# One stage for the tables and scores of a graph attention layer

### Which function is being tuned?

```python
def _L0_gnn_ref(h, src, dst, W_lin, b_lin, W_gat, attn_l, attn_r, gat_bias):
    h = h @ W_lin + b_lin
    h_in = h
    feat = (h @ W_gat).reshape(N, NUM_HEADS, OUT_DIM)
    el = jnp.sum(feat * attn_l, axis=-1)
    er = jnp.sum(feat * attn_r, axis=-1)
    e = jax.nn.leaky_relu(el[src] + er[dst], 0.2)
    m = jax.ops.segment_max(e, dst, num_segments=N)
    e = jnp.exp(e - m[dst])
    s = jax.ops.segment_sum(e, dst, num_segments=N)
    a = e / s[dst]
    msg = feat[src] * a[:, :, None]
    out = jax.ops.segment_sum(msg, dst, num_segments=N)
    ...
    return h_in + out

x = x + _L0_gnn_ref(_layernorm(x, axis=-1), src, dst, ...)
x = x + _L0_ffn_ref(_layernorm(x, axis=-1)[None], ...)[0]
x = x + _L1_gnn_ref(_layernorm(x, axis=-1), edge_index, ...)   # sums by src
x = x + _L1_ffn_ref(_layernorm(x, axis=-1)[None], ...)[0]
```

### What does the change do?

One function, front, takes the place of gat_tables, edge_tables and gat_scores, without a barrier between them. The statistics of x and the count of src come first; then one loop over 25 computes the places of a bucket and takes one tile's products out of the banks. ScalarE does the normalization and the copies of the weights. The bias of the linear part is added by a matmul of one row. The count of dst and both tables follow behind the loop, and two of the four matmuls per table are left out or done ahead. el and er lie side by side. The attention vectors come as one laid-out array instead of 16 small loads. In setup the edge loads are split into 112 and 15 partitions, and x comes over ScalarE's queue; its landing is waited for in front. 12 chunks are sent in the first stage and 14 in slice_attention.

```diff
+EVEN = EFULL - EFULL % 16
...
-SENT_BY_SCORES, SENT_BY_SLICES, SENT_BY_MESSAGES = (0, 10), (10, 26), (26, EC // SEND)
+SENT_BY_SCORES, SENT_BY_SLICES, SENT_BY_MESSAGES = (0, 12), (12, 26), (26, EC // SEND)
...
-                    sp.dma_start(dst[0:EFULL, :], src[0:EFULL * EC].rearrange("(p j) -> p j", j=EC)).then_inc(loaded, 16)
+                    for a, b in ((0, EVEN), (EVEN, EFULL)):
+                        sp.dma_start(dst[a:b, :], src[a * EC:b * EC].rearrange("(p j) -> p j", j=EC)).then_inc(loaded, 16)
                     sp.dma_start(dst[EFULL:EFULL + 1, 0:EREST], row(src[EFULL * EC:E])).then_inc(loaded, 16)

                 sp.dma_start(following[0:EFULL, :], t["dst_following"]).then_inc(loaded, 16)
-                sp.wait_ge(x_filled, 1)
-                sp.dma_start(k.xs[:, 0:(NT - 1) * D].rearrange("p (i d) -> p i d", d=D),
-                             t["x"][0:(NT - 1) * P, :].rearrange("(i p) d -> p i d", p=P)).then_inc(pads_stored, 16)
-                sp.dma_start(k.xs[0:TAIL, (NT - 1) * D:NT * D], t["x"][(NT - 1) * P:N, :]).then_inc(pads_stored, 16)
-
                 sp.wait_ge(pads_made, 5)
...
                 sp.dma_start(t["rec_src"][EP:ER, :], pad2[:]).then_inc(pads_stored, 16)
-                sp.wait_ge(pads_stored, 64)
+                sp.wait_ge(pads_stored, 32)
+
+            @block.scalar
+            def _(act):
+                act.wait_ge(x_filled, 1)
+                nc.scalar.dma_start(k.xs[:, 0:(NT - 1) * D].rearrange("p (i d) -> p i d", d=D),
+                                    t["x"][0:(NT - 1) * P, :].rearrange("(i p) d -> p i d", p=P)).then_inc(k.x_loaded, 16)
+                nc.scalar.dma_start(k.xs[0:TAIL, (NT - 1) * D:NT * D], t["x"][(NT - 1) * P:N, :]).then_inc(k.x_loaded, 16)
...
-                dve.wait_ge(loaded, 80)
+                dve.wait_ge(loaded, 112)
...
-def edge_tables(k, sb, sem):
...
-def gat_tables(k):
...
-def gat_scores(k):
...
+def front(k):

...
+            @block.sync
+            def _(sp):
+                load_weights(k, sp, loaded, [
+                    (w_gat[:], chunks(t["w_gat"])), (w_lin_t[:], chunks(t["w_lin_t"])),
+                    (b_col[:], t["b_lin_cols"]), (att[:], chunks(t["attn_cols"])),
+                    (w_all[:, :, 0:D], chunks(t["w_lin"])), (bias_row[:, 0:D], row(t["b_lin"]))])
+                sp.wait_ge(low_kept, 1)
+                sp.dma_start(t["low_rows"].rearrange("(b j p) -> j b p", b=4, p=P), low_t[:]).then_inc(low_stored, 16)
+                sp.wait_ge(low_stored, 16)
+
+                def fetch(c, s, ring):
+                    if not isinstance(c, int) or c >= 2:
+                        sp.wait_ge(hot_made, LEVEL * (c - 1))
+                    sp.dma_start(low[:, s, :], row(t["low_rows"][bass.ds(c * COLS, COLS)]).to_broadcast([P, COLS])).then_inc(
+                        low_landed[s], 16)
+
+                fetch(0, 0, 0)
+                fetch(1, 1, 0)
+
+                def store(i, o):
+                    sp.wait_ge(added, i + 1)
+                    sp.dma_start(t["gat_rows"][bass.ts(i, P), :], out[:, o, :]).then_inc(stored[o], 16)
+
+                staggered(sp, [(store, 0)])
+                with sp.Fori(1, LOOKS // 2) as q:
+                    for s in range(2):
+                        fetch(q * 2 + s, s, q)
+                for o in range(4):
+                    sp.wait_ge(stored[o], 16 * len(range(o, NT, 4)))
+                sp.wait_ge(rec_ready, 4)
+                sp.dma_start(t["rec_gat"][0:EP, :].rearrange("(p j) c -> p (j c)", p=P), rec[:]).then_inc(rec_stored, 16)
+                sp.wait_ge(rec_stored, 16)
+
...
+                nc.gpsimd.memset(k.el_er[:, NT * 2 * H1:], 0.0).then_inc(padded, 1)
+                nc.gpsimd.memset(pos[:], 0.0).then_inc(padded, 1)
...
+                pool.wait_ge(positions_ready, 1)
                 send_edges(pool, sender, t["rec_src"], *SENT_BY_SCORES)
...
+                step(nc.vector.tensor_scalar(bkt_i[:], k.src_i[:], 7, None, ALU.arith_shift_right))
+                step(nc.vector.tensor_copy(bkt[:], bkt_i[:]))
...
+                def count(n):
+                    for b in range(NT):
+                        last = nc.vector.tensor_scalar(junk[:], bkt[:], float(b), 0.0, ALU.is_equal, ALU.add,
+                                                       accum_out=counts[:, n, b:b + 1])
+                        if b < NT - 1:
+                            step(last)
+                    last.then_inc(counted, 1)
...
+                dve.wait_ge(k.x_loaded, 32)
+                emit_norm(k, dve, st, mv, stats_ready, sqrt_ready, step)
+                nc.vector.scalar_tensor_tensor(out=mv[:, 2, :], in0=mv[:, 0, :], scalar=-1.0, in1=mv[:, 4, :],
+                                               op0=ALU.mult, op1=ALU.mult).then_inc(scaled, 1)
+                count(1)
...
+                step(nc.vector.tensor_copy(k.dst_f[:], k.dst_i[:]))
+                step(nc.vector.tensor_copy(src_f[:], k.src_i[:]))
+                rec2 = k.edge_rec[:].rearrange("p (j c) -> p j c", c=2)
+                step(nc.vector.tensor_copy(rec2[:, :, 0], k.dst_i[:]))
+                step(nc.vector.tensor_copy(rec2[:, :, 1].bitcast(F32), src_f[:]))
+                dve.wait_ge(ranked, 1)
+                step(nc.vector.tensor_copy(tot[:], k.ps[:, 7, 0:NT]))
+                step(nc.vector.tensor_tensor_scan(off[:], k.ones_e[:, 0:NT], tot[:], -1.0, ALU.mult, ALU.add))
+                step(nc.vector.tensor_tensor(off[:], off[:], tot[:], ALU.subtract))
+                step(nc.vector.tensor_tensor(off[:], off[:], k.ps[:, 7, 32:32 + NT], ALU.add))
+                dve.wait_ge(w_ready, 1)
+                dve.wait_ge(padded, 2)
+                dve.wait_ge(numbered, 2)
+
+                def leave(i):
+                    bank, xsl = 2 + 2 * (i % 2), k.xs[:, bass.ts(i, D)]
+                    dve.wait_ge(product, i + 1)
+                    nc.vector.tensor_tensor(xsl, xsl, k.ps[:, bank, 0:D], ALU.add)
+
+                    if i >= 4:
+                        dve.wait_ge(stored[i % 4], 16 * (i // 4))
+                    nc.vector.tensor_tensor(out[:, i % 4, :], k.ps[:, bank, D:2 * D], bias[:, 0:D], ALU.add)
+                    nc.vector.tensor_tensor(k.el_er[:, bass.ts(i, 2 * H1)], k.ps[:, bank + 1, 0:2 * H1],
+                                            bias[:, D:], ALU.add).then_inc(added, 1)
+
+                for i in range(NT):
+                    step(nc.vector.tensor_scalar(member[:], bkt[:], float(i), None, ALU.is_equal))
+                    step(nc.vector.tensor_tensor_scan(scan[:], k.ones_e[:], member[:], off[:, i:i + 1], ALU.mult, ALU.add))
+                    step(nc.vector.tensor_tensor(member[:], member[:], scan[:], ALU.mult))
+                    step(nc.vector.tensor_tensor(pos[:], pos[:], member[:], ALU.add))
+                    leave(i)
+                nc.vector.tensor_copy(k.pos_i[:], pos[:]).then_inc(positions_ready, 1)
+                dve.wait_ge(added, NT)
+
+                step(nc.vector.tensor_scalar(bkt_i[:], k.dst_i[:], 7, None, ALU.arith_shift_right))
+                step(nc.vector.tensor_copy(bkt[:], bkt_i[:]))
+                count(0)
...
+                for n, (base, start, tile) in enumerate(((k.base_dst, k.start_dst, k.tile_dst),
+                                                         (k.base_src, k.start_src, k.tile_src))):
+
+                    dve.wait_ge(sized, n + 1)
...
+                act.wait_ge(scaled, 1)
+
+                def norm_row(i, o):
+
+                    if not isinstance(i, int) or i >= 4:
+                        act.wait_ge(turned, i - 3)
+                    nc.scalar.activation(xn[:, o, :], k.xs[:, bass.ts(i, D)], ACT.Identity, bias=mv[:, 2, bass.ds(i, 1)],
+                                         scale=mv[:, 4, bass.ds(i, 1)]).then_inc(normed, 1)
+
+                def keep_turned(i, o):
...
+                staggered(act, [(norm_row, 0), (keep_turned, 1)])
...
+                pe.wait_ge(counted, 1)
+                pe.wait_ge(low_kept, 1)
+                nc.tensor.matmul(k.ps[:, 7, 0:NT], k.ones[:], counts[:, 1, :], start=True, stop=True)
+                nc.tensor.matmul(k.ps[:, 7, 32:32 + NT], k.tri_strict[:], counts[:, 1, :], start=True,
+                                 stop=True).then_inc(ranked, 1)
...
+                    for c in range(KC):
+                        nc.tensor.matmul(k.ps[:, bank, :], xt[:, o, bass.ts(c, P)], w_all[:, c, 0:2 * D],
+                                         start=c == 0, stop=False)
+                    nc.tensor.matmul(k.ps[:, bank, 0:D], k.ones[0:1, :], bias_row[:, 0:D], start=False, stop=True)
...
+                pe.wait_ge(added, NT)
+                pe.wait_ge(counted, 2)
+                for n in range(2):
+                    if n:
+                        pe.wait_ge(table_ready, 1)
+                    nc.tensor.matmul(k.ps[0:NT, 0, 0:1], counts[:, n, :], k.ones[:, 0:1], start=True,
+                                     stop=True).then_inc(sized, 1)
```

(251 more changed lines are left out.)

136 lines of the change are left out of this document (3 added, 133 removed).

### Where does the old version spend its time?

How to read it: one execution, slowest core, us unless ns; L and a number is a source line. 1 busy time by engine, 2 the same in 40 slices (tenths; PEclk the granted TensorE clock), 3 DMA queues, 4 the chain that set the end, 5 groups by cost and what they waited for, 6 DMA issues and landing times. The chain is left out here.

```text
span 2578.0 us, 50194 instructions
## 1 busy us (share of the span) xinstructions
PE 1804.9 (70%) x10653; PEld 1378.4 (53%) x10654; DVE 1757.2 (68%) x4178; ACT 539.9 (21%) x950; POOL 1433.1 (56%) x1496
## 2 busy tenths in 40 slices
PE   2810882488888887099631788888888699267994
PEld 1500871366656555056530476666666477157993
DVE  2679888477777776878412576676766666866774
ACT  0100000111111111022100133333332122124762
POOL 0001777677777775177776377777776111305872
PEclk9955996688888887589775899999999799659997
DMA  2100320344444445100000244444445100142225
GB/s 69 51 30 0 102 72 22 97 109 111 109 111 109 109 110 80 33 6 1 1 1 19 68 106 106 107 107 105 105 106 95 33 0 0 56 145 63 85 86 180
DMA packets 219328, 187.34 MB, mean 73 GB/s; under 512 B 153406, under 2 KB 183360, under 8 KB 218946
## 3 DMA queue, kind: packets, MB, share of 16 engines
q0 software_dynamic: 58624, 126.32, 18.0%
q1 hardware_dynamic: 160578, 59.74, 9.2%
HBM read 160.20 MB, written 25.70 MB: 72 GB/s over the span
## 5 line engine op out<-in xcount | busy, mean ns | idle before, releaser
L1606 POOL DMA_INDIRECT p_rows<-tab_msg_rows,p_rec x416 | 398.2, 957 | 161.6 <-issue 126.4
L946 POOL DMA_INDIRECT p_rows<-tab_gat_rows,p_rec x416 | 411.1, 988 | 137.1 <-issue 126.1
L176 POOL DMA_INDIRECT tab_rec_src<-p_pair,p_place x392 | 406.9, 1038 | 137.8 <-issue 114.8
L1137 PE MATMUL banks<-p_msg,p_hot 128*128 128x264 f32 x832 | 313.8, 525 | 7.7 <-DVE p_acc L1013 7.7
L1657 DVE TENSOR_TENSOR large<-large,banks 128x257 f32 x416 | 174.5, 419 | 150.4 <-issue 92.9
L1738 PE MATMUL banks<-large,p_hot_t 128*128 x832 | 211.6, 398 | 70.3 <-DVE p_msg L1646 42.0
L1137 PEld LDWEIGHTS banks<-p_msg,p_hot 128*128 128x128 f32 x832 | 186.2, 251 | 93.3 <-DVE p_acc L1013 56.1
L1738 PEld LDWEIGHTS banks<-large,p_hot_t 128*128 128x128 f32 x832 | 152.5, 193 | 128.4 <-issue 111.1
L1748 PE MATMUL banks<-p_msg,p_hot 128*128 128x257 f32 x832 | 208.7, 388 | 14.5 <-DVE large L1657 14.4
L1013 DVE TENSOR_TENSOR p_acc<-p_acc,banks 128x264 f32 x416 | 177.8, 427 | 32.3 <-issue 3.4
L849 PE MATMUL banks<-p_digits,p_hot 128*128 128x104 bf16 x2352 | 122.0, 213 | 101.6 <-DVE p_hot L757 83.8
(11 more groups left out here) (468 smaller groups left out, 3834.9 us busy)
## 6 DMA issues: line engine op xcount, KB each, us to landing
p_low<-tab_low_rows SPq DMA_DIRECT2D x14, 896.0 KB
p_rec<-tab_rec_gat SPq DMA_DIRECT2D x416, 9.0 KB
p_rows<-tab_gat_rows,p_rec POOLq DMA_INDIRECT x416, 2.8
p_rec<-tab_rec_src SPq DMA_DIRECT2D x416, 1.0 KB
p_rows<-tab_msg_rows,p_rec POOLq DMA_INDIRECT x416, 2.8
tab_rec_src<-p_pair,p_place POOLq DMA_INDIRECT x392
p_w_l<-in_e_w SPq DMA_DIRECT2D x8, 512.0 KB, 7.5
p_w<-in_e_w SPq DMA_DIRECT2D x8, 512.0 KB
```

What stands on the lines that cost most here:

```text
L176: nc.gpsimd.indirect_dma_start(table[0:EP, :], bass.IndirectOffsetOnAxis(ap=place[:, s, j:j + 1], axis=0), pair[:, s, j, :], None).then_in ...
L946: nc.gpsimd.indirect_dma_start(rows[:, s, :], None, t["gat_rows"][:, :], bass.IndirectOffsetOnAxis(ap=rec[:, s, 0:1], axis=0)).then_inc(ro ...
L1137: nc.tensor.matmul(k.ps[:, 4 + n, 0:W], hot[:, c * BATCH + n, :], msg[:, c, n, :], start=True, stop=True).then_inc(multiplied, 1)
L1606: nc.gpsimd.indirect_dma_start(rows[:, s, :], None, t["msg_rows"][:, :], bass.IndirectOffsetOnAxis(ap=rec[:, s, 0:1], axis=0)).then_inc(ro ...
```

### How long did it take before?

| what | value |
|---|---|
| time, median of 3 runs | 2582.68 us (2581.63 to 2582.87) |
| the profiled execution | 2580.14 us, span 2578.0 us |
| mean granted TensorE clock | 0.839 |
| busy: PE, VectorE, GpSimd, ScalarE | 70%, 68%, 56%, 21% |

### What was expected?

A chain through VectorE and GpSimd was taken as the bound, GpSimd's sends ending both stages; 70 us from the first stage and 37 us from slice_attention make 107 us less: 2477 us, between 2455 and 2510.

### What happened to the run time?

Change in run time: -4.2%.

| | before | after |
|---|---|---|
| median | 2582.15 us | 2472.37 us (2470.52 to 2476.2) |
| ratio, 95% interval | | 0.9578 (0.9561 to 0.9595) |
| span of the profiled execution | 2578.0 us | 2468.9 us |
| mean granted TensorE clock | 0.839 | 0.855 |

The account below looks back on a forecast made before the run.

Parts of the forecast that it names:

- GpSimd is the last engine: GpSimd's last sends end gat_scores 20.6 us and slice_attention 64.0 us behind VectorE's last operation; GpSimd stays last after the change.
- Places ready about 105 us earlier: First stage: places of the second sort, which release GpSimd's sends, ready near 141 us instead of 247.1 us.
- forecast: 15, 40 and 50: Ahead of the places: statistics start 15 us earlier, loops take 40 us less, 50 us of other work falls away or is hidden.
- One loop instead of two: First stage: the shared loop takes some 89 us where the two loops took 62 and 67, 40 us less.
- VectorE's scores end about 72 us earlier, GpSimd about 70: First stage: tables behind the places hold VectorE's gain to 72 us; GpSimd ends near 398 us instead of 468.
- the 20 to 22 that were forecast: First stage: GpSimd needs twelve chunks instead of ten, at 20 to 22 us each.
- Two chunks out of slice_attention, 37 us: slice_attention: two chunks leave, 28 sends at 1.26 us and two preparations, 37 us, all gained.
- the sum: Whole kernel: 70 us from GpSimd's earlier end in the first stage and 37 us from slice_attention, together 107 us less.
- the two terms that were 3.8 and 3.5 us too small: The terms of 70 us for GpSimd's end in the first stage and 37 us for slice_attention.
- The opposite way: Shared loop: TensorE falls to half clock, 8 to 9 us a tile, scores delayed, about 2590 us; chance of slower 0.02.

### Why was the prediction right?

The main cause: GpSimd's sends, the indirect transfers that write the edges in their order by src (14 to a chunk), end both the first stage and slice_attention. The change lets them begin 107.6 us earlier, as the edges' places in that order are ready at 139.5 us instead of 247.1 us, and takes two of 16 chunks out of slice_attention. It was forecast at 2477 us and measured at 2472.37 us.

- **GpSimd is the last engine.** The prediction took the stage's end from GpSimd's last send and not from VectorE's. With the count of dst moved ahead of the loop, the same VectorE work ended 0.8 us earlier and the stage behind it still began 17.7 us later; the kernel took 0.0057 of 2585 us, 15 us, longer. So the moment at which the places are ready sets the end.
- **Places ready about 105 us earlier.** Measured 107.6 us. Of it the statistics begin 13.0 us earlier, the loops take 87.4 us instead of 62.2 + 67.0, which is 41.8 us less, and the rest, 52.8 us, is the count of dst, both tables, the wait for the weights and the stage switch, no longer ahead of the places (forecast: 15, 40 and 50). Of the 52.8 us only the count of dst was tried by itself: put ahead of the loop again, it made the places 15.7 us later.
- **One loop instead of two.** The forecast was 40 us and the two loops of before give 41.8. With the loop taken apart in the kernel after, places came 65.9 us later and the kernel took about 61 us more; VectorE worked 20.9 of 86.4 us in the tiles' part, TensorE not at all in the 67 us of the other. That is more than 41.8 because a tile alone takes 3.2 us there, against 2.33 in the kernel before: TensorE has the bias matmul on top, 0.7 us a tile, which the shared loop hides behind VectorE's 3.4 us a turn.
- **Setup.** Put alone into the kernel before, it gave 15.7 us.
- **VectorE's scores end about 72 us earlier, GpSimd about 70.** Measured 75.0 and 73.8 us. The twelve chunks took 21.1 us each (141.4 to 394.3 us), inside the 20 to 22 that were forecast.
- **Two chunks out of slice_attention, 37 us.** Mis-sized: the stage became 40.5 us shorter (313.8 to 273.3 us). Its last send ended 38.2 us sooner (263.8 us after the stage began, against 302.0), and from there to the next stage's first instruction 2.3 us less passed (9.2 against 11.5 us). With the old division put back the stage took 313.7 us again, while the stage behind the first began 18.2 us earlier; the kernel lost about 22 us.
- **What the sum left out.** From the last send to the first instruction of gat_edges, the stage behind the first, 7.3 us pass now, 4.6 us before. From message_tables to the end the span takes 3.9 us more than before, but executions of the same code differ by that much: with the new setup put alone into the kernel before, it took 1189.3 us from there, against 1184.2 us before and 1188.1 us after. These losses nearly cancel the two terms that were 3.8 and 3.5 us too small, so it is luck that the sum (107 us against 109.8) came out closer than its terms.

The opposite way, TensorE falling to the half clock inside the shared loop, did not come: the granted clock was 0.97 there, with TensorE busy 83.1 of 88 us. The half clock came ahead of the loop instead: between 40 and 50 us, with TensorE busy under 0.6 us, the granted clock was 0.50, in this kernel and with the loop taken apart. In the shared loop it was 0.67 over the first 5 us and 0.98 behind them. With the loop taken apart it was 0.57 over the first 17 us, and the first three tiles were 5.9 and 4.7 us apart, where later ones were 3.2 at 1.00.

The Trainium skill, page "SBUF — State Buffer", section "SBUF: two separate sides", says that descriptors of transfers issued by GpSimd are written over a port pair that some VectorE operations lock. What this trace shows agrees: while VectorE builds a mask for 5.47 us, one send lasts 5.53 us, against 0.96 us when VectorE rests; the kernel before has the same pair (5.50 and 5.53 us), so it is no part of the gain. The timeline of the kernel after, VectorE and GpSimd:

```profile
175.84 5.47 DVE L621 TENSOR_TENSOR p_mask<-iota,p_high_f 128x5096 bf16<-128x5096 f32 x1 [0.16 <-DVE p_digits L616]
177.08 5.53 POOL L177 DMA_INDIRECT tab_rec_src<-p_pair,p_place  x1 [0.30 <-issue]
```

Left open: how setup's 15.7 us divide between the split edge loads and the other queue for x. The Trainium skill, page "DMA: Bandwidth & Descriptors", section "Why a DMA increments its semaphore by 16 and not by 1", says that a transfer runs on the largest number of DMA engines up to 16 that divides its partitions, so that 127 partitions go to one and 112 to all 16. The trace agrees: between 3 and 18 us the kernel before moved 24 GB/s at a DMA share of 0.07, about one engine of 16, and x moved only behind that; the kernel after moved edges and x together between 3 and 15 us, 294 GB/s at a share of 0.95, and the wait for the edges ended at 15.7 us instead of 20.5 us. Since both parts of setup changed at once, no run here shows what each is worth. Nor was the normalization on ScalarE, or the bias matmul, tried by itself.

### What carries over to other kernels?

Ask of each stage which engine works last ahead of its barrier, and what releases that engine's first work; moving 16 us of VectorE work from ahead of that release to behind it was worth 15 us, though VectorE's own end did not move. Two loops that lean on different engines are worth one loop (here 87 us instead of 129); both engines were 94% busy in the shared one, so little is left there. Background transfers are divided among stages by who ends last: two chunks taken from a stage that the sends outlasted by 64 us and put into one that they then outlasted by 22 us paid about 22 us net.

### What did the runs show of the hardware?

- Behind a stage's last indirect send, the next stage's first instruction came 4.6 us later where the stage had sent 10 chunks (two traces), 7.3 us with 12 (three), 9.2 us with 14 (three) and 11.5 us with 16 (three). In slice_attention 9.2 and 11.5 us differ by the division of the chunks alone, so there a chunk costs some 1.1 us behind the sends, beside some 18 us of sending. The last send's packets had moved within 1 us; what is waited for is not shown.
- With the store of the records last instead (10 chunks in the first stage of the kernel after), the stage was over within 1.5 us of its landing: it was issued at 372.6 us, waited for 9.4 us, and the next stage's first transfer was issued at 383.5 us. That is why the old division of the chunks shortened the first stage by 18.2 us and not by the 11 us expected.
- GpSimd sends every 1.26 us while VectorE rests (0.96 and 0.30), and every 1.85 us beside VectorE's scans, where a send lasts 1.55 us. On the timeline of the kernel after:

```profile
361.43 1.01 DVE L671 TENSOR_TENSOR_SCAN p_hot_scans<-p_cut,p_carry,p_el 128x392 f32<-128x392 f32 x1
362.36 1.01 DVE L672 TENSOR_TENSOR_SCAN p_hot_scans<-p_cut,p_carry,p_el 128x392 f32<-128x392 f32 x1
362.58 1.54 POOL L177 DMA_INDIRECT tab_rec_src<-p_pair,p_place  x1 [0.30 <-issue]
```
